# First cross attention of a two-layer decoder: four heads to a group, scores and transposes in the same four banks

### Which function is being tuned?

```python
# x is the context (16, 375, 256), latents the normalised tokens (16, 112, 256)
xn = layer_norm(x, g1, b1)
ln_lat = layer_norm(latents, g2, b2)
q = ln_lat @ Wq
kv = jnp.concatenate([xn, ln_lat], axis=1) @ Wkv
k, v = jnp.split(kv, 2, axis=-1)
q, k, v = (to_heads(q), to_heads(k), to_heads(v))
weight = jnp.einsum('bhld,bhnd->bhln', q * scale, k * scale)
weight = jnp.where(full_mask[:, None, None, :], weight, neg)
weight = jax.nn.softmax(weight.astype(jnp.float32), axis=-1)
out = jnp.einsum('bhln,bhnd->bhld', weight, v)
return out @ Wout          # after the heads are joined again
```

### What does the change do?

Heads go four at a time: a batch has four groups. TensorE writes the scores of a group into four banks, the masked scores go straight into the buffer of the weights, the exponential and the normalising work there in place, and the transposes of a group's weights go into the banks of the scores too, each after the next group's score there has been masked. The buffers of a batch's first and third group are four rows of their own; those of the second and fourth lie in a buffer of a later stage, and in the last batch in that of the context rows. All four sums are inverted together. The order of TensorE is written out: two key blocks, two value blocks and half the queries of a batch are projected before its first scores, and the rest follows between the groups. The evictions of VectorE and ScalarE are ordered anew, and the waits for the three projection banks stand at the places of use.

```diff
-        s_sb, p = ph.sb("s", [S, 2, KEYS]), ph.sb("p", [S, 2, 2, KEYS])
+        p_even, p_last = ph.sb("p_even", [S, 4, KEYS]), ph.sb("p_last", [S, KEYS])
+        p_odd = spare_rows[0:S].rearrange("p b d -> p (b d)")
+        p_final = w.c_rows[0:S].rearrange("p k t d -> p (k t d)")
         low, total = ph.sb("low", [S, H]), ph.sb("total", [S, H])
-        inv = ph.sb("inv", [S, 2, 2])
-        pT = ph.sb("pT", [KT, 2, 4 * S])
+        inv = ph.sb("inv", [S, 2, 4])
+        pT = ph.sb("pT", [KT, 4, 4 * S])
...
-        score_ps, pT_ps = ph.banks("score", 2), ph.banks("pT", 2)
+        score_ps = ph.banks("score", 4)
...
-        Q_BANK = (2, 0)
+        Q_BANK = (0, 1)
         K_BANK = (2, 0, 2, 0, 2, 0, 0, 1)
-        V_BANK = ((1, 1, 1, 2), (1, 2, 0, 1))
+        V_BANK = ((1, 2, 0, 1), (1, 2, 1, 2))
         IN_BANK = (2, 0)
         OUT_BANK = 1
         INPUT_BANK, ROUTE_BANK = 0, 2
+
+        def p_of(j, a, last):
+
+            if j % 2 == 0:
+                return p_even[:, a, :]
+            if a == 3:
+                return p_last[:]
+            return (p_final if last else p_odd)[:, a * KEYS:(a + 1) * KEYS]
...
+            def normalise_p(b, j, last):
+                wait_apart(pool, inv_ready, b * G + j + 1, passed)
+                for a in range(4):
+                    nc.gpsimd.tensor_tensor(p_of(j, a, last), p_of(j, a, last),
+                                            inv[:, j % 2, a:a + 1].broadcast_to([S, KEYS]), ALU.mult).then_inc(pn_ready, 1)
...
-            def mask_score(b, h):
-
-                if h == 0:
+            def mask_scores(b, j, last):
+                if j == 0:
                     dve.wait_ge(bias_ready, b + 1)
-                since(dve, exp_ready, b * H + h - 1)
-                wait_apart(dve, score_done, b * H + h + 1, passed)
-                nc.vector.tensor_tensor_reduce(s_sb[:, h % 2, :], score_ps[0:S, h % 2, 0:KEYS], bias[:], -SCALE, 3.4e38,
-                                               ALU.add, ALU.min, low[:, h:h + 1]).then_inc(masked_ready, 1)
+                for a in range(4):
+                    h = 4 * j + a
+                    wait_apart(dve, score_done, b * H + h + 1, passed)
+                    nc.vector.tensor_tensor_reduce(p_of(j, a, last), score_ps[0:S, a, 0:KEYS], bias[:], -SCALE, 3.4e38,
+                                                   ALU.add, ALU.min, low[:, h:h + 1]).then_inc(masked_ready, 1)
+
+            def copy_pT(b, j):
+                for a in (1, 3):
+                    dve.wait_ge(pT_done, b * H + 4 * j + a + 1)
+                    nc.vector.tensor_copy(pT[:, a, :], score_ps[0:KT, a, 0:4 * S]).then_inc(pT_odd_ready, 1)
+
+            def invert_totals(b, j):
+                dve.wait_ge(exp_ready, b * H + 4 * j + 4)
+                nc.vector.reciprocal(inv[:, j % 2, :], total[:, 4 * j:4 * j + 4]).then_inc(inv_ready, 1)
...
-            def exp(b, h):
-                since(act, pT_done, b * H + h - 3)
+            def exp(b, j, a, last):
+                h = 4 * j + a
                 act.wait_ge(masked_ready, b * H + h + 1)
-                nc.scalar.activation(p[:, h // 2 % 2, h % 2, :], s_sb[:, h % 2, :], ACT.Exp, scale=-1.0, bias=low[:, h:h + 1],
+                nc.scalar.activation(p_of(j, a, last), p_of(j, a, last), ACT.Exp, scale=-1.0, bias=low[:, h:h + 1],
                                      accum_out=total[:, h:h + 1]).then_inc(exp_ready, 1)
 
-            def copy_pT(b, i):
-                since(act, pv_done, b * HP + i)
-                act.wait_ge(pT_done, b * H + 2 * i + 1)
-                nc.scalar.activation(pT[:, 0, :], pT_ps[0:KT, 0, 0:4 * S], ACT.Copy).then_inc(pT_even_ready, 1)
+            def copy_pT(b, j):
+                for a in (0, 2):
+                    act.wait_ge(pT_done, b * H + 4 * j + a + 1)
+                    nc.scalar.activation(pT[:, a, :], score_ps[0:KT, a, 0:4 * S], ACT.Copy).then_inc(pT_even_ready, 1)
...
@@ the DVE loop body, new lines alone @@
             def body(b, first, last):
+                for j in range(G):
+                    mask_scores(b, j, last)
+                    if j == 0:
+                        take_values(b, 0, 3)
+                        if not first:
+                            copy_pT(b - 1, G - 1)
+                        split_keys(b, 2)
+                        split_keys(b, 3)
+                        invert_totals(b, 0)
                         split_queries(b, 1)
+                        if not last:
+                            context_stats(b + 1)
...
@@ TensorE: scores, transposes and value sums @@
+            def score(b, j):
+                if j % 2 == 0:
+                    pe.wait_ge(q_lo_ready, b * 2 + j // 2 + 1)
+                pe.wait_ge(k_lo_ready, b * HP + 2 * j + 2)
+                for i in (2 * j, 2 * j + 1):
+                    heads = [(score_ps[0:S, 2 * (i % 2) + a, 0:KEYS], slice(a * DH, (a + 1) * DH)) for a in range(2)]
+                    for out, at in heads:
+                        nc.tensor.matmul(out, q_hi[at, i, :], kT_hi[at, i, :], start=True, stop=False)
+                    for out, at in heads:
+                        nc.tensor.matmul(out, q_hi[at, i, :], kT_lo[at, i, :], start=False, stop=False)
+                    for out, at in heads:
+                        nc.tensor.matmul(out, q_lo[at, i, :], kT_hi[at, i, :], start=False, stop=True).then_inc(score_done, 1)
+
+            def transpose_p(b, j, last, masked):
+                for a in range(4):
+                    if masked is not None:
+                        pe.wait_ge(masked_ready, masked + a + 1)
+                    pe.wait_ge(pn_ready, b * H + 4 * j + a + 1)
                     for t in range(4):
-                        done = nc.tensor.transpose(pT_ps[0:KT, a, t * S:(t + 1) * S], p[:, i % 2, a, t * KT:(t + 1) * KT],
-                                                   ident[0:S, 0:S])
+                        done = nc.tensor.transpose(score_ps[0:KT, a, t * S:(t + 1) * S],
+                                                   p_of(j, a, last)[:, t * KT:(t + 1) * KT], ident[0:S, 0:S])
                     done.then_inc(pT_done, 1)
 
+            def weigh_values(b, j):
+                if j % 2 == 0:
+                    pe.wait_ge(v_even_ready, b * 4 + j + 2)
+                    pe.wait_ge(v_odd_ready, b * 4 + j + 2)
+                    since(pe, oT_lo_ready, b * 2 + j // 2)
+                pe.wait_ge(pT_even_ready, (b * G + j) * 2 + 2)
+                pe.wait_ge(pT_odd_ready, (b * G + j) * 2 + 2)
+                for i in (2 * j, 2 * j + 1):
+                    for t in range(4):
+                        for a in range(2):
+                            done = nc.tensor.matmul(oT_ps[a * DH:(a + 1) * DH, 0, (i % 4) * S:(i % 4 + 1) * S],
+                                                    v[:, t, (2 * i + a) * DH:(2 * i + a + 1) * DH],
+                                                    pT[:, 2 * (i % 2) + a, t * S:(t + 1) * S],
+                                                    start=(t == 0), stop=(t == 3))
                 done.then_inc(pv_done, 1)
...
@@ the TensorE loop body and what follows it @@
             def body(b, first, last):
+                score(b, 0)
+                project_v(0, 2)
+                pe.wait_ge(v_even_ready, b * 4 + 1)
+                project_v(0, 3)
+                if not first:
+                    transpose_p(b - 1, 3, False, b * H)
+                pe.wait_ge(v_odd_ready, b * 4 + 1)
+                project_k(2)
+                pe.wait_ge(v_even_ready, b * 4 + 2)
+                project_k(3)
+                pe.wait_ge(v_odd_ready, b * 4 + 2)
+                project_q(1)
+                if not first:
+                    weigh_values(b - 1, 3)
+
+                score(b, 1)
+                pe.wait_ge(k_lo_ready, b * HP + 3)
+                project_k(4)
+                pe.wait_ge(k_lo_ready, b * HP + 4)
+                project_k(5)
+                transpose_p(b, 0, last, b * H + 4)
+                pe.wait_ge(q_lo_ready, b * 2 + 2)
+                project_v(1, 0)
+                pe.wait_ge(k_lo_ready, b * HP + 5)
+                project_v(1, 1)
+                weigh_values(b, 0)
+
+                score(b, 2)
+                project_k(6)
+                pe.wait_ge(v_even_ready, b * 4 + 3)
+                project_k(7)
+                transpose_p(b, 1, last, b * H + 8)
+                pe.wait_ge(v_odd_ready, b * 4 + 3)
+                if not last:
+                    pe.wait_ge(norm_ready, b * 4 + 5)
+                    transpose_inputs(b + 1, 0)
+                    pe.wait_ge(k_lo_ready, b * HP + 7)
+                    transpose_inputs(b + 1, 1)
+                pe.wait_ge(k_lo_ready, b * HP + 8)
+                project_v(1, 2)
+                if not last:
+                    pe.wait_ge(kvT_ready, b * KC + KC + 1)
+                project_v(1, 3)
+                if not last:
+                    pe.wait_ge(kvT_ready, b * KC + KC + 2)
+                    project_q(0)
```

(238 more changed lines are left out.)

112 lines of the change are left out of this document (32 added, 80 removed).

### What did one profiled run look like?

How to read it: one execution, slowest core, us unless ns; L and a number is a source line. 1 busy time by engine, 2 the same in 40 slices (tenths; PEclk the granted TensorE clock), 3 DMA queues, 4 the chain that set the end, 5 groups by cost and what they waited for, 6 DMA issues and landing times. The chain is left out here.

```text
span 1677.5 us, 33383 instructions
## 1 busy us (share of the span) xinstructions
PE 1607.9 (96%) x11462; PEld 1298.7 (77%) x11462; DVE 1103.1 (66%) x2594; ACT 797.9 (48%) x2229; POOL 552.0 (33%) x589
## 2 busy tenths in 40 slices
PE   7999899999999999999999998999999899987998
PEld 6877678787787788787878776899988767755675
DVE  6566467666776666766667765455665478857786
ACT  2356345444455445444545543255512477753542
POOL 1022223333443333433333433445360033345100
PEclk9999999999999999999999999999999999998999
DMA  4100210000000000000000201477520000020000
GB/s 105 40 21 1 84 48 12 11 10 0 10 10 10 10 9 1 10 10 10 10 5 5 67 1 52 161 245 240 171 77 22 26 2 2 1 62 1 1 22 22
DMA packets 48808, 67.45 MB, mean 40 GB/s; under 512 B 11826, under 2 KB 42770, under 8 KB 46034
## 3 DMA queue, kind: packets, MB, share of 16 engines
q1 hardware_dynamic: 47186, 62.66, 11.8%
q0 software_dynamic: 1536, 3.67, 0.7%
HBM read 57.02 MB, written 9.31 MB: 40 GB/s over the span
## 5 line engine op out<-in xcount | busy, mean ns | idle before, releaser
L724 POOL TENSOR_TENSOR l0x_p<-l0x_p,l0x_inv 112x488 f32<-112x488 f32 x256 | 261.6, 1042 | 425.1 <-DVE l0x_inv L837 423.9
L964 ACT ACTIVATE l0x_p<-l0x_s,l0x_low 112x488 f32<-112x488 f32 x256 | 177.9, 696 | 254.9 <-DVE l0x_low L826 222.7
L826 DVE CUSTOM_DVE_ANT_0 l0x_s<-l0x_score_ps,l0x_bias 112x488 f32<-112x488 f32 x256 | 160.2, 663 | 93.6 <-PE l0x_score_ps L1117 85.6
L1125 PEld LDWEIGHTS l0x_pT_ps<-ident,l0x_p 112*122 112x122 f32 x1024 | 99.5, 139 | 46.4 <-issue 40.3
L1138 PE MATMUL l0x_oT_ps<-l0x_pT,l0x_v 122*64 122x112 f32 x2048 | 127.1, 266 | 5.0 <-ACT l0x_pT L970 3.7
L1138 PEld LDWEIGHTS l0x_oT_ps<-l0x_pT,l0x_v 122*64 122x64 f32 x2048 | 99.4, 137 | 40.5 <-issue 31.7
L1125 PE MATMUL l0x_pT_ps<-ident,l0x_p 112*122 112x112 f32 x1024 | 126.7, 266 | 1.5 <-POOL l0x_p L724 1.5
L813 DVE TENSOR_TENSOR l0x_kT_lo<-l0x_proj_ps,l0x_kT_hi 128x488 fp32r<-128x488 f32 x128 | 84.1, 666 | 58.0 <-ACT l0x_kT_hi L954 58.0
L1082 PE MATMUL l0x_proj_ps<-l0x_wkv_hi,l0x_kvT_hi 128*122 128x512 f32 x256 | 105.7, 413 | 2.1 <-DVE l0x_kvT_lo L795 1.4
L1073 PE MATMUL l0x_proj_ps<-l0x_kvT_hi,l0x_wkv_hi 128*128 128x488 f32 x256 | 103.7, 405 | 0.1
L1084 PE MATMUL l0x_proj_ps<-l0x_wkv_hi,l0x_kvT_lo 128*122 128x512 f32 x256 | 101.4, 396 | 0.0
(11 more groups left out here) (413 smaller groups left out, 4090.1 us busy)
## 6 DMA issues: line engine op xcount, KB each, us to landing
l0f_w<-in_l0f_w SPq DMA_DIRECT2D x21, 1024.0 KB, 4.7
l0x_c_in<-in_ctx SPq DMA_DIRECT2D x16, 375.0 KB
l1x_gram_context<-in_ctx SPq DMA_DIRECT2D x10, 375.0 KB
sorted_x<-l0x_zeros SPq DMA_DIRECT2D x1, 2816.0 KB, 15.5
l0f_xs<-sorted_x SPq DMA_DIRECT2D x21, 128.0 KB, 2.3
sorted_y<-l0f_z SPq DMA_DIRECT2D x21, 128.0 KB, 2.0
l0f_w<-in_ctx SPq DMA_DIRECT2D x6, 375.0 KB
l0x_wkv<-in_l0x_wkv SPq DMA_DIRECT2D x2, 1024.0 KB, 9.6
```

The source lines that it names most:

```text
L724: nc.gpsimd.tensor_tensor(p[:, i % 2, a, :], p[:, i % 2, a, :], inv[:, i % 2, a:a + 1].broadcast_to([S, KEYS]), ALU.mult).then_inc(pn_read ...
L826: nc.vector.tensor_tensor_reduce(s_sb[:, h % 2, :], score_ps[0:S, h % 2, 0:KEYS], bias[:], -SCALE, 3.4e38, ALU.add, ALU.min, low[:, h:h + ...
L964: nc.scalar.activation(p[:, h // 2 % 2, h % 2, :], s_sb[:, h % 2, :], ACT.Exp, scale=-1.0, bias=low[:, h:h + 1], accum_out=total[:, h:h + ...
L1125: done = nc.tensor.transpose(pT_ps[0:KT, a, t * S:(t + 1) * S], p[:, i % 2, a, t * KT:(t + 1) * KT], ident[0:S, 0:S])
```

### What were the times without the change?

| what | value |
|---|---|
| time, median of 3 runs | 1684.7 us (1676.62 to 1685.03) |
| profiled execution, span | 1677.5 us |
| its mean granted TensorE clock | 0.989 |
| TensorE matmul busy | 1607.9 us, 96% |
| TensorE weight load busy | 1298.7 us, 77% |
| VectorE busy | 1103.1 us, 66% |
| ScalarE busy | 797.9 us, 48% |
| GpSimd busy | 552.0 us, 33% |
| first and last score matmul of the stage start at | 222.2 and 1018.7 us |

### Did it help?

Run time stayed within half a per cent, down by 0.43%.

The changed kernel takes 1676.1 us (median of 4 runs, 1673.24 to 1679.06) against 1684.7 us beside it; the ratio is 0.9957, with a 95% interval of 0.9943 to 0.997. By that ratio the change saves about 7 us, or 0.4%; the two medians lie 8.6 us apart. The profiled execution spans 1674.8 us. Beside the experiments further down, the kernel before took 1683.3 us (median of 7 runs).

What follows compares the result with a forecast made beforehand. TensorE was taken to bound the kernel; 16 fewer operand-type changes a batch at 0.09 us gave 23 us, or 12 us if only 8 counted. It took 18 us, predicting 1667 us, range 1652 to 1688 us.

Steps and rivals of the forecast that it cites:

- the new handoffs: Inside the loop, masks and normalising between engines: four masks just fit, normalising has most of a 12 us group.
- TensorE sets the pace, and a shorter stream of matmuls is what pays: Where the change acts, TensorE shows no idle time from 400 to 500 us; the saved second buffer gains nothing.
- Half as many groups save 0.7 to 1.4 us a batch: In TensorE's stream, operand-type changes fall from 32 to 16 a batch: 12 to 23 us in 16 batches, 18 taken.
- The cost is that of a change of operand type, up to 0.09 us each way: Between TensorE's matmul kinds, switching rounded and plain float32 costs up to 0.09 us beyond the 0.22 us pace.
- Masks and normalising just fit into the new order: In each group, four masks take 2.65 us beside two projections of about 1.3 us; normalising takes 4.2 of 12 us.
- The last group stands exposed, about 2 us more: After the last group, normalising four weights stands exposed, about 2 us more than for two heads.
- The strongest way to slower: At the masks, TensorE waits 0.6 us for VectorE in 64 groups: 38 us lost, 1705 us; chance of slower 0.16.

### Why the forecast gain was more than twice the measured one

The kernel was forecast to gain 18 us (1667 us, with 1652 to 1688 us as the range) and gained about 7 (1676.1 us). The step that failed is the one on the new handoffs: it put their cost inside the loop at nothing, because the four masks of a group just fit between the projections. Measured, TensorE waits twice for VectorE in the third group of every batch, and these two waits cost 1.18 us a batch. That is the main cause of the small gain: with two things put in another order and no other work, the kernel went from 1676.1 to 1662.4 us, and the batch from 49.95 to 48.77 us. The saving itself was forecast too small, and it is luck that the two errors partly cancel and leave the time inside the range.

- *TensorE sets the pace, and a shorter stream of matmuls is what pays.* Right. Before, no matmul of TensorE waited inside the loop (290 to 948 us); with the two waits removed none waits there again, and the batch is 1.81 us shorter. Writing the masked scores straight into the weights' buffer was not tried alone, so that it gains nothing by itself is argued from this and not shown.
- *Half as many groups save 0.7 to 1.4 us a batch; 18 us were taken in all.* Right in direction, too small in size: 1.81 us a batch, which is 29 us in 16 batches.
- *The cost is that of a change of operand type, up to 0.09 us each way.* This step was wrong too. When a group's value sums are done in two halves with a projection between them, going to them and back once more costs 0.34 us; with the transposes halved in the same way it costs 0.03 us, though both are plain float32 between rounded projections. Value sums fill half of the array's columns and scores half of its rows; the transposes take the array whole. The way from scores to projections costs 0.11 us above the pace without any change of type. The Trainium skill, "TensorEngine Tiling (Array Packing)", section "Key Properties", states that a change of the tiling mode drains TensorE; the 0.34 against 0.03 us agree with it. No run changes the used part of the array alone, so that it is the cause stays likely and not shown. Where the 1.81 us lie is read from the starts in a middle batch, before against the changed kernel without its two waits: value sums 7.34 to 6.74 us, scores 6.81 to 6.05, transposes 6.10 to 5.93, everything else 30.34 to 30.05. The scores gave most, and no run split them.
- *Masks and normalising just fit into the new order.* Between 298 and 948 us no transpose waits for a mask or a normalised weight, so this holds as far as it went. But the reckoning followed the four masks only to the transposes, and here it failed. The masks also hold up what VectorE and ScalarE do behind them, and a batch has three projection banks, each soon needed again. In the batch looked at, the last key block's bank was emptied at 489.4 us and the next inputs came at 491.3 us, just when TensorE stood before them. The 1.18 us in each batch are about 18 us in the 15 batches that take inputs for a next one.
- *The last group stands exposed, about 2 us more.* This did not come about: its weights were ready at 1009.97 us, and TensorE came to them only at 1019.57 us. In its written order it first finished the router steps, with 0.63 us of waiting in each of the last four. Its granted clock was 0.50, the lower level of 1.2 GHz, from 1010 to 1020 us, and 32 value sums took 3.26 us instead of 1.75. With the last group's work mixed between the router steps the end was 6.3 us shorter and the kernel took 1671.0 us.
- *The strongest way to slower: VectorE late to the masks, 0.6 us in each of 64 groups.* The mechanism was near, the place and the number were not: VectorE was late, in one group of four, and the bill came at the evictions behind the masks.

The sum: 29 us saved by fewer groups, about 18 us lost to the two waits, about 5 us lost at the two ends of the stage, which leaves about 6 us. The 5 us are a remainder and not a measurement: the profiled stage shrank by 5.3 us; 13 batches give 8.2, the remaining three would have given 1.9 at the same rate, and so 8.2 + 1.9 - 5.3 = 4.8 us are missing. No run says where all of them lie. The end with mixed router steps, 6.3 us shorter, shows that the last batch alone has that much to give. Low clock at the end is not new either: the kernel before shows 0.72 and 0.60 from 1025 to 1035 us, about 7 us at the lower level against about 14 now.

### What carries over to other kernels?

When work is grouped more coarsely, follow the longer burst to everything queued behind it on the engine that serves it, not only to its direct consumer: the buffers that this engine empties late are where the saved time comes back. When TensorE never idles, read its step from start to start across each border between kinds of matmul; in this kernel one more way to the value sums and back cost 0.34 us, and one more way to the transposes and back 0.03. Before a longer batch is put down to the edit, look for a new wait, in the rows of the weight loads too: the matmul behind a weight load that waited 0.2 us showed no wait of its own. In a last iteration that lacks the next one's work, check that an order written for the full loop does not put ready work behind waiting work.

### What was not expected of the hardware?

Going from full-width projections in rounded float32 to full-width transposes in plain float32 cost nothing (a step of 0.23 us where 0.23 is the pace), while scores to projections, both in rounded float32, cost 0.33 us where 0.22 is the pace. And the granted clock fell from 1.00 to 0.73 and then to 0.50 (the column behind the busy times) in the stretch where router steps alternate with waits of 0.63 us. Which waits bring this about is not shown: earlier in the same batch the changed kernel waited 1.30, 0.99 and 0.63 us between 987 and 994 us and stayed at 1.00 until 1005 us, while with the two waits of each batch removed the same place had waits of 0.62, 0.99 and 0.63 us and the clock fell there (0.79 and 0.53 from 975 to 985 us).

```profile
1000.00:1005.00 5.00, 5.00 (x52) 5.00 (x51) 3.08 (x10) 3.76 (x10) 0.00 (x0) 1.00 0.00 0
1005.00:1010.00 5.00, 3.73 (x27) 3.17 (x27) 4.12 (x7) 1.09 (x2) 4.02 (x4) 0.73 0.00 0
1010.00:1015.00 5.00, 3.73 (x19) 3.04 (x19) 0.00 (x0) 1.09 (x2) 0.00 (x0) 0.50 0.00 0
```
